# Chunk rotors from the times by ScalarE, block 5 unsummed, and a tail split by parity

## The edit

The product of time and frequency for the chunk rotors is no longer written to PSUM by VectorE. ScalarE computes the whole turns straight from `t_row`, one 128x128 operation a block, and VectorE forms the fraction as times by frequency less whole turns, one operation a block, all ahead of the first key fraction. ScalarE takes over the frequencies' scaling and one cast of `xpd`. The load of the last piece of `w_k` goes ahead of `w_v_t`, and its cast ahead of whole(2). The probed rows of block 5 are not summed by GpSimd: TensorE projects cosine and sine rows one after the other, after the parts of block 7. The sum of block 6 and its projection are done by parity, as are the gates. The copy of the parts goes ahead of the root, the reciprocal behind the last sum, the squares ahead of key_trig(7), and GpSimd does the even gate.

```diff
+UNSUMMED = (5,)
-            sp.dma_start(wvt[:, :, :], ...).then_inc(s_wvt, 16)
             sp.dma_start(piece(wk_in, 2), piece(w_k, 2)).then_inc(s_wk[2], 16)
+            sp.dma_start(wvt[:, :, :], ...).then_inc(s_wvt, 16)
# GpSimd
             def sum_probed(c):
+                if c in UNSUMMED:
+                    return
                 pool.wait_ge(s_aprobe, c + 1)
-                nc.gpsimd.tensor_tensor(rows[:, COS, :], rows[:, COS, :], rows[:, SIN, :], ALU.add).then_inc(s_asummed, 1)
+                for cols in (slice(0, T),) if c < CB - 2 else (slice(0, L), slice(L, T)):
+                    nc.gpsimd.tensor_tensor(rows[:, COS, cols], rows[:, COS, cols], rows[:, SIN, cols], ALU.add).then_inc(s_asummed, 1)
...
+            pool.wait_ge(s_silu, 2)
+            nc.gpsimd.tensor_tensor(parity(gt[:, :, :], EVEN), parity(gt[:, :, :], EVEN), parity(inv_sqrt_t..., EVEN), ALU.mult).then_inc(s_gate[EVEN], 1)
# VectorE
-            def rotor_turns(g):
...
+            def chunk_r(g):
+                for c in blocks_of(g):
+                    dve.wait_ge(s_chunk_n, c + 1)
+                    cols = slice(PH_END + c * NL, PH_END + (c + 1) * NL)
+                    fractions = nc.vector.scalar_tensor_tensor(rot_r[:, cols], ps_times, freq_turns[:, c:c + 1], rot_n[:, cols], ALU.mult, ALU.subtract)
+                fractions.then_inc(s_rr, 1)
             def split_sums(a):
-                dve.wait_ge(s_tr_pd, a + 1)
-                nc.vector.tensor_copy(xpd[0][:, cols], ps_tiles[a]).then_inc(s_pdhi, 1)
+                if a == 0:
+                    dve.wait_ge(s_tr_pd, 1)
+                    nc.vector.tensor_copy(xpd[0][:, cols], ps_tiles[a]).then_inc(s_pdhi[0], 1)
...
-            nc.vector.tensor_scalar(freq_turns[:, :], par[:, FREQ], 1.0 / TWO_PI, None, ALU.mult).then_inc(s_freq, 1)
-            rotor_turns(1)
             rotor_r(0)
             rotor_abs()
...
-            rotor_turns(2)
-            coefficients()
+            chunk_r(1)
+            chunk_r(2)
             for n, e in enumerate((ODD, EVEN)):
                 dve.wait_ge(s_xhi, n + 1)
                 nc.vector.tensor_tensor(tiles_of(xnT[1], e), ...).then_inc(s_xlo, 1)
-            rotor_turns(3)
-            rotor_r(1)
+            coefficients()
+            chunk_r(3)
             for n, e in enumerate((ODD, EVEN)):
                 dve.wait_ge(s_n, n + 1)
                 first_fraction(e)
...
-                if c == 7:
-                    dve.wait_ge(s_heps, 1)
-                    nc.vector.reciprocal(h_rinv[:, :], h_rms[:, 2, :]).then_inc(s_rinv, 1)
                 scan_assoc(c)
...
-                if c == 0:
-                    rotor_r(2)
-                    rotor_r(3)
...
+            dve.wait_ge(s_heps, 1)
+            nc.vector.reciprocal(h_rinv[:, :], h_rms[:, 2, :]).then_inc(s_rinv, 1)
             odd_rows = assoc[:, (CB - 1) % NP, :, ODD, :]
...
-            dve.wait_ge(s_gate, R)
             dve.wait_ge(s_out, 1)
             for e in (EVEN, ODD):
+                dve.wait_ge(s_gate[e], (1, 2)[e])
# ScalarE
+            def chunk_n(g):
+                if g == 1:
+                    act.wait_ge(s_trow, 1)
+                for c in blocks_of(g):
+                    nc.scalar.mul(rot_n[:, PH_END + c * NL:PH_END + (c + 1) * NL], t_row[:, :], freq_turns[:, c:c + 1]).then_inc(s_chunk_n, 1)
             def silu():
                 act.wait_ge(s_down, 1)
                 act.wait_ge(s_rinv, 1)
-                for r in range(R):
+                for r in (0, 2, 1, 3):
                     nc.scalar.activation(gt[:, r, :], ps_ff[0][:, r * DM:(r + 1) * DM], ACT.Silu, scale=h_rinv[:, r:r + 1]).then_inc(s_silu, 1)
-                for r in range(R):
-                    act.wait_ge(s_silu, r + 1)
-                    nc.scalar.mul(gt[:, r, :], gt[:, r, :], inv_sqrt_t[:, r:r + 1]).then_inc(s_gate, 1)
+                for n, r in enumerate((1, 3)):
+                    act.wait_ge(s_silu, n + 3)
+                    nc.scalar.mul(gt[:, r, :], gt[:, r, :], inv_sqrt_t[:, r:r + 1]).then_inc(s_gate[ODD], 1)
...
+            act.wait_ge(s_par, 16)
+            nc.scalar.mul(freq_turns[:, :], par[:, FREQ], 1.0 / TWO_PI).then_inc(s_freq, 1)
+            act.wait_ge(s_freq, 1)
+            chunk_n(1)
             rotor_n(0)
-            rotor_n(1)
             rotor_trig(0)
             k_high(0)
+            chunk_n(2)
+            chunk_n(3)
...
             whole(1)
+            act.wait_ge(s_tr_pd, 2)
+            nc.scalar.copy(xpd[0][:, L:T], ps_tiles[1]).then_inc(s_pdhi[1], 1)
             rotor_abs(1)
             rotor_trig(1)
+            k_high(2)
             whole(2)
             key_trig(1)
             outer_scaled(0)
-            k_high(2)
-            rotor_n(2)
-            rotor_n(3)
             for c in range(CB):
...
+                if c == 5:
+                    for r in range(1, R):
+                        squares(r)
                 if c + 2 < CB:
                     key_trig(c + 2)
...
                 if c == 5:
-                    for r in range(1, R):
-                        squares(r)
                     part_weights(7)
                 if c == 6:
                     act.wait_ge(s_trig, through(CB - 1))
                     nc.scalar.copy(ps_probe, trig[:, (CB - 1) % NT, :, 0:L]).then_inc(s_probe, 1)
+                    act.wait_ge(s_parts, CB)
+                    nc.scalar.copy(parts[:, :, :].rearrange("p n m -> p (n m)"), ps_parts).then_inc(s_copied, 1)
                     act.wait_ge(s_hss, R)
                     nc.scalar.activation(h_rms[:, 1, :], h_sum[:, :], ACT.Sqrt, scale=1.0 / FF).then_inc(s_hroot, 1)
                     act.wait_ge(s_hroot, 1)
                     nc.scalar.activation(h_rms[:, 2, :], h_rms[:, 1, :], ACT.Identity, bias=RMS_EPS).then_inc(s_heps, 1)
-                    act.wait_ge(s_parts, CB)
-                    nc.scalar.copy(parts[:, :, :].rearrange("p n m -> p (n m)"), ps_parts).then_inc(s_copied, 1)
             silu()
# TensorE
+            def project_parity(c, e):
+                if c in UNSUMMED:
+                    pe.wait_ge(s_aprobe, c + 1)
+                else:
+                    pe.wait_ge(s_asummed, sum(b not in UNSUMMED for b in range(c + 1)) + (c == CB - 2 and e == ODD))
+                return project_assoc(c, e, assoc[:, c % NP, :, e, :], 2 if c in UNSUMMED else 1)
+            def project_probed(c):
+                project_parity(c, EVEN)
+                project_parity(c, ODD).then_inc(s_passoc, 1)
...
-            pe.wait_ge(s_rx, 4)
+            pe.wait_ge(s_rr, 4)
             values(0)
...
-                if c == 1:
-                    pe.wait_ge(s_rr, 4)
-                if 0 < c < CB - 1:
-                    project_summed(c - 1)
+                if 0 < c < CB - 2:
+                    project_probed(c - 1)
...
                 if c:
                     for p in POSITION_AT[c - 1][1:] if c == 6 else POSITION_AT[c - 1]:
                         project_parts(p)
+                if c == CB - 2:
+                    project_probed(c - 1)
...
             for r in range(R):
                 spread(r)
+            project_parity(CB - 2, EVEN)
             pe.wait_ge(s_last, 1)
             project_assoc(CB - 1, EVEN, last, 2)
-            project_summed(CB - 2)
+            project_parity(CB - 2, ODD)
             pe.wait_ge(s_last, 3)
             project_assoc(CB - 1, ODD, assoc[:, (CB - 1) % NP, :, ODD, :], 1).then_inc(s_out, 1)
```

More of the change, by code:

```diff
@@ L170, in build @@
         ps_back = [b.rearrange("p (a l) -> p a l", l=NL) for b in ps_ff]
-        ps_turns = (ps_pd, ps_share, ps_parts, ps_total)
-        ps_times = ps_v[:, 0:NL]
+        ps_phases, ps_times = ps_pd[:, 0:PH_END], ps_v[:, 0:NL]
         ps_out = ps_total.rearrange("p (r m) -> p r m", m=DM)
@@ L178, in build @@
         s_stats, s_aggr, s_veps, s_rstd, s_q = (sem(n) for n in ("stats_done", "aggr_done", "var_eps_done", "rstd_done", "q_steps"))
-        s_xn, s_tr_xn, s_tr_pd, s_xhi, s_xlo, s_pdhi, s_pdlo = (sem(n) for n in ("xn_done", "xn_transposed", "xn_sums_transposed", "xnT_hi", "xnT_lo", "xpd_hi", "xpd_lo"))
+        s_xn, s_tr_xn, s_tr_pd, s_xhi, s_xlo, s_pdlo = (sem(n) for n in ("xn_done", "xn_transposed", "xn_sums_transposed", "xnT_hi", "xnT_lo", "xpd_lo"))
+        s_pdhi = [sem(f"xpd_hi_{n}") for n in range(2)]
         s_wkhi, s_wklo, s_wvhi, s_wvlo = (sem(n) for n in ("w_k_hi", "w_k_lo", "w_v_hi", "w_v_lo"))
-        s_tps, s_freq, s_rx, s_rn, s_rr, s_rabs, s_rsin, s_rot, s_coef = (sem(n) for n in ("t_row_in_psum", "freq_turns_done", "rotor_turns", "rotor_n", "rotor_r", "rotor_abs", "rotor_sin", "rotor_done", "coef_done"))
+        s_tps, s_freq, s_rx, s_chunk_n, s_rn, s_rr, s_rabs, s_rsin, s_rot, s_coef = (sem(n) for n in ("t_row_in_psum", "freq_turns_done", "phase_turns", "chunk_n", "rotor_n", "rotor_r", "rotor_abs", "rotor_sin", "rotor_done", "coef_done"))
         s_wlag, s_wpart, s_lag, s_lagged = (sem(n) for n in ("w_lag_done", "w_part_done", "lag_done", "lags_copied"))
```

(36 more changed lines are left out.)

## The program it belongs to

```python
xn = _layernorm(x)                                   # 512 x 128
k = exp(1j * 10.0 * (xn @ Wk)); v = xn @ Wv          # 512 x 1024
rotors = exp(1j * (t[:, None, None] * freqs))        # t = 0..511
k_shifted = roll(k, 1, axis=1); k_shifted[:, 0] = 0
out_pos   = real(cumsum(v * rotors) * conj(rotors)) / sqrt(t + 1)
out_assoc = real(cumsum(v * conj(k_shifted)) * k) / sqrt(t + 1)
s = (out_pos * gate[:, 0] + out_assoc * gate[:, 1]) @ Wo
# ternary_linear: weights to -1, 0, 1; the input divided by its root mean square
g = silu(ternary_linear(gelu(ternary_linear(xn, w_up)), w_down))
out = x + s * g
```

## The kernel as it stood

| | before |
|---|---|
| time, median of 3 runs (us) | 74.27 (73.83 to 80.29) |
| profiled execution: its own time, and span of its slowest core (us) | 73.61, 71.9 |
| spans of the 8 cores (us) | 70.7 to 71.9 |
| mean granted TensorE clock, by core | 0.984 to 1.000 |
| busy: PE, DVE, ACT, POOL (us) | 60.6, 60.8, 58.4, 58.4 |
| chain of waits: ACT, PE, DVE, DMA | 29%, 25%, 19%, 11% |

### One profiled run, no edit

The page is one execution under the profiler, slowest core; times in us unless marked ns, Lnnn a source line. Parts: engine busy times, 40 slices in busy tenths (PEclk is TensorE's granted clock), DMA queues, the critical chain, the costliest instruction groups (busy, mean ns, idle before and its releaser), DMA issues.

```text
span 71.9 us, 1153 instructions; the slowest of 8 cores (70.7 to 71.9 us)
## 1 busy us (share of the span) xinstructions
PE 60.6 (84%) x305; PEld 45.1 (63%) x305; DVE 60.8 (85%) x143; ACT 58.4 (81%) x148; POOL 58.4 (81%) x66
## 2 busy tenths in 40 slices
PE   3999699479999995999999999997899959789500
PEld 1334366256675792989549868994599939489400
DVE  3089949999999999989999999999989999699350
ACT  3405548939999999999999989999999989999100
POOL 6909649997999999999998799999999989990000
PEclk9999999999999999999999999999999999999997
DMA  0519799981000000000000000000000000000013
GB/s 0 155 36 182 138 270 219 306 266 41 0 5 0 0 14 0 0 0 0 0 0 0 0 0 5 0 0 0 9 0 0 5 0 0 0 0 0 0 36 109
DMA packets 4326, 3.23 MB, mean 45 GB/s; under 512 B 352, under 2 KB 3680, under 8 KB 4320
## 3 DMA queue, kind: packets, MB, share of 16 engines
q1 hardware_dynamic: 4176, 3.15, 16.9%
q10 hardware_dynamic: 144, 0.02, 0.2%
HBM read 2.90 MB, written 0.26 MB: 44 GB/s over the span
## 4 chain that ended last, share of the span: by engine, by line
ACT 29%; PE 25%; DVE 19%; DMA 11%; issue 9%; SPq 1%; DVEq 0%; ACTq 0%
DMA wv_in<-w_v_dram 7%; PE psum L795 7%; ACT w_part L599 6%; PE psum L737 6%; PE psum L781 5%; DMA xt<-x_dram 4%; ACT h_sq L623 4%; DVE assoc L383 3%; PE psum L833 3%; ACT hT L627 3%; DVE turn_r L336 3%; PE psum L773 2%; PE psum L812 2%; ACT outer L592 2%; DVE psum L376 2%
## 5 line engine op out<-in xcount | busy, mean ns | idle before, releaser
L279 POOL TENSOR_TENSOR assoc<-assoc,trig 128x1024 f32<-128x1024 f32 x7 | 16.6, 2376 | 1.0 <-DVE assoc L388 0.9
L267 POOL TENSOR_TENSOR turned<-pos_s,rot 128x512 f32<-128x512 f32 x8 | 10.2, 1278 | 0.3
L599 ACT ACTIVATE w_part<-wo,coef 128x128 f32<-128x128 f32 x32 | 10.2, 422 | 0.0
L383 DVE TENSOR_TENSOR_SCAN assoc<-psum,assoc 128x255 f32<-128x255 f32 x16 | 10.0, 668 | 0.0
L285 POOL TENSOR_TENSOR assoc<-assoc 128x512 f32<-128x512 f32 x7 | 9.0, 1279 | 0.5
L773 PE MATMUL psum<-w_part,y 128*128 128x256 f32 x32 | 8.2, 385 | 0.9 <-POOL y L274 0.9
L781 PEld LDWEIGHTS psum<-wo,assoc 128*128 128x128 f32 x60 | 8.0, 196 | 0.4
L781 PE MATMUL psum<-wo,assoc 128*128 128x128 f32 x60 | 8.2, 280 | 0.0
L730 PE MATMUL psum<-warm_pe 128*128 128x512 bf16 x16 | 6.1, 562 | 1.2 <-DVE warm_pe L442 1.2
L376 DVE SCALAR_TENSOR_TENSOR psum<-psum,par,trig 128x512 f32<-128x512 f32 x8 | 6.0, 756 | 0.8 <-ACT trig L577 0.2
L773 PEld LDWEIGHTS psum<-w_part,y 128*128 128x128 f32 x32 | 5.6, 190 | 1.6 <-POOL y L274 1.1
(11 more groups left out here) (139 smaller groups left out, 171.6 us busy)
## 6 DMA issues: line engine op xcount, KB each, us to landing
wv_in<-w_v_dram SPq DMA_DIRECT2D x2, 256.0 KB, 6.1
wo<-w_o_dram SPq DMA_DIRECT2D x2, 256.0 KB, 7.3
wvt<-w_v_t_dram SPq DMA_DIRECT2D x1, 512.0 KB, 9.4
xt<-x_dram SPq DMA_DIRECT2D x1, 256.0 KB, 2.9
wk_in<-w_k_dram SPq DMA_DIRECT2D x1, 256.0 KB, 9.5
wu_in<-w_up_t_dram SPq DMA_DIRECT2D x1, 256.0 KB, 7.1
wd_in<-w_down_t_dram SPq DMA_DIRECT2D x1, 256.0 KB, 7.2
out_dram<-res SPq DMA_DIRECT2D x2, 128.0 KB, 2.2
```

The costliest lines, as they stand in the source:

```text
L267: nc.gpsimd.tensor_tensor(turned[:, :, :, :], pos_s[:, c % 2, :, :].unsqueeze(2).broadcast_to((P, 2, 2, NL)), chunk_rotors(c).unsqueeze(1) ...
L279: nc.gpsimd.tensor_tensor(rows, rows, trig[:, c % NT, :, :], ALU.mult).then_inc(s_aprobe, 1)
L383: nc.vector.tensor_tensor_scan(row, ps_assoc[:, j, 0:L - 1], row, 0.0, ALU.add, ALU.add).then_inc(s_ascan, 1)
L599: nc.scalar.mul(w_part[:, c, n, :], wo[:, c, :], coef[:, c, n:n + 1]).then_inc(s_wpart, 1)
```

## Measured

Slower: a run takes 1.2% more time than it did.

| | before | after |
|---|---|---|
| time, median (us) | 74.13 (6 runs) | 74.82 (6 runs) |
| ratio of after to before | 1 | 1.0118, 95% interval 1.0079 to 1.0158 |
| profiled execution: its time, span of its slowest core (us) | 73.61, 71.9 | 74.76, 73.0 |
| busy: PE, DVE, ACT, POOL (us) | 60.6, 60.8, 58.4, 58.4 | 61.7, 60.6, 60.7, 57.9 |
| first key fraction by VectorE starts, 8 cores (us) | 9.65 to 10.84 | 11.19 to 11.48 |

The kernel is slower by 1.2%. The first gate operation is VectorE's multiplication of the output sum by the gate, at the end. The last two lines of the table, read from the timelines of all cores, already split the loss: the pipeline starts later on every core, and takes 0.4 us more from its start to its end.

What follows compares the result with a forecast made beforehand. Bounds: TensorE's gapless stretch released by VectorE's fraction(2), and a tail hanging on ScalarE's late copy of the parts. The front gains nothing, the tail 1.15 us; taking 1.1 from about 73.9 gives 72.8 us, range 71.7 to 74.0.

Steps and rivals of the forecast that it cites:

- within 2%: Whole kernel: the time stays within 2% of before, chance 0.63; faster by over 2% had 0.3, slower 0.07.
- only 0.96 us was idle: Ahead of the first fraction: VectorE's idle time there, into which all eight new rotor operations move.
- about 0.2 us late: Start of the pipeline: the first fraction comes about 0.2 us late, with the eight operations ahead of it.
- The eight new fractions: VectorE's rotors ahead of the first fraction: eight operations of about 0.30 us each in a row, 2.4 us.
- TensorE enters its gapless stretch when it did: From 17.31 us: fraction(2) also needs whole(2), so TensorE starts its gapless stretch unchanged, nothing gained.
- VectorE's lighter loop: VectorE loses 1.5 us of products and 1.4 of 1.6 of old fractions; less work, but nothing gained.
- 1.15 us less: Tail: VectorE's last addition ends near 66.0, the output is ready two products later, at 66.45 instead of 67.6.
- The parts were to be copied at about 61.8 us: Tail, ScalarE: the parts are copied at about 61.8 instead of 63.1 us, so their spread leaves the path.
- the added products of block 5: Tail: TensorE pays 8 more products, 1.1 us, in its former wait; GpSimd saves a 1.27 us sum.
- That the Silu table would be loaded ahead of the reciprocal: Tail, ScalarE: load precedes the reciprocal at 64.9 us, silu starts at once, the even gate ends near 66.4.
- The way named as the strongest to the other side: Eight operations delay first fractions over 0.5 us, Silu load waits, even gate ends 67.7, tail gives nothing: 74.4 us.

## Looking back

### Why the prediction was wrong

The forecast was 72.8 us, 1.1 less than the 73.9 that it took for the kernel before; 74.82 was measured, a ratio of 1.0118 (1.0079 to 1.0158). That the time stayed within 2%, which was held the likeliest, came about by none of the steps forecast.

The main cause of the loss is that VectorE's three coefficient operations, moved behind the low part of `xnT`, now meet GpSimd's computation of the low part of `w_k`, and one of them is held until it ends: the three take 1.1 to 1.4 us, for work of 0.35, on every core, ahead of the first key fraction on which the whole pipeline hangs. With these operations alone put back ahead, the kernel took 74.0 us (ratio 1.0007, 0.9970 to 1.0045); with the order kept and their gates read from PSUM, 74.17 (1.0019, 0.9980 to 1.0058); with only the tail put back (the sums of blocks 5 and 6, the copy, the squares, the reciprocal and the gates) and all that stands ahead of the loop left as changed, the loss stayed (1.0102, 1.0045 to 1.0159).

The Trainium skill, "SBUF — State Buffer", section "SBUF: two separate sides", says that VectorE and GpSimd share a pair of ports under an exclusive lock: of a VectorE operation with two SBUF inputs and a GpSimd operation that reads SBUF, the one that starts first has the pair to its end, and the other is blocked. The trace agrees: 0.91 us with two SBUF inputs beside the low part of `w_k`, 0.16 with one.

Point by point:

- Ahead of the first fraction "only 0.96 us was idle", so that it was expected "about 0.2 us late": this step failed, and the term that it left out is the moved coefficients, put at no cost. The first fraction came 0.64 us late on the slowest core and 1.4 on the middle one. The eight new fractions cost 2.2 us, near the 2.4 summed, but the coefficients lengthened by 0.5 to 0.75 us against the 0.63 that they took before. With them put back ahead, the slowest core started no later than before (10.73 against 10.84 us) and the middle one 0.5 later. I put this 0.5 down to the eight fractions, which at the forecast 2.4 us replaced only 1.9 us of work there (1.5 for the products of time and frequency, 0.4 for one old fraction). Nor was there slack to fill: the idle 0.96 us was that of one core whose `w_v` came late, while on core 0 of the same execution the first fraction, at 9.67 us, followed VectorE's own work without a wait.
- "TensorE enters its gapless stretch when it did", because it also hangs on ScalarE's whole turns: this step failed. It entered at 17.77 us instead of 17.31. ScalarE was no bound of its own, as it waited 1.06 us for the first fraction itself. The late start went through to the end nearly whole: wherever the clock stayed up, a core needs 56.6 to 57.2 us from its first fraction to VectorE's first multiplication by the gate (but for three cores that lost time elsewhere), whenever that fraction comes.
- VectorE's lighter loop was to bring nothing. With the old tail it brought about 0.2 us (56.6 instead of 56.8 us), which the late start hid.
- "1.15 us less" in the tail: this step failed as well. The parts were to be copied at about 61.8 us, so that their spread leaves the path, the added products of block 5 to fit in a wait of TensorE, and the output to follow VectorE's last addition by two products. With all ahead of the loop as before and the new tail, VectorE's last addition ended at 65.89 us, as forecast (66.0), but the output was ready at 67.93 instead of 66.45. The copy ended at 62.54, as it needs the products of block 7's parts, and these ended at 62.39 in the kernel before already, which the forecast overlooked. From these products on TensorE has no wait left: in the kernel after it streams without a gap for 7.13 us (1.10 for the parts of block 7, 1.88 for the unsummed block 5, 1.79 for the spread, 2.37 for the last two blocks), and VectorE waits 1.92 us for it. The price of the added products was not the fault: with block 5 summed the stream was 6.21 us, 0.9 shorter, against the 1.1 forecast; their place was. In that kernel the new tail had a ratio of 1.0011 (0.9972 to 1.0049), no gain.
- That the Silu table would be loaded ahead of the reciprocal was read from the start of the kernel, where a load began while the memset that its activation waits for was running. It was wrong here: ScalarE sat 0.72 us idle and started the load only behind the reciprocal, and the even gate ended at 68.44 us instead of 66.4. It was not yet what ended the kernel after, as TensorE ended at 68.76; with all ahead of the loop as before and block 5 summed again it was, at 67.31 us against 67.12.
- The way named as the strongest to the other side was late first fractions, by the eight operations, and a Silu load that waits, so that the tail gives nothing. Both came, and it was taken for the less likely way. But the lateness of the slowest core came from the coefficients, and the tail gave nothing because of TensorE's stream, so that its price, 74.4 us against 74.82, was near in part by luck. In the first profile a lower clock adds to it: the way from the first fraction to the multiplication by the gate took 57.2 us with a granted clock down to 0.81, and 56.8 in another profile of the same kernel without. In that other set of runs the clock stayed up and the ratio was 1.0184 (1.0104 to 1.0263), so the clock does not explain the loss.

### What to carry to other kernels

Before moving a VectorE operation, look what GpSimd does at its new place: with two SBUF operands it can be held for the whole of a GpSimd operation, and no wait shows, only its length. Read idle time that is to be filled from all cores: the slowest core has waits that the others lack, and they become the slowest. In a tail, sum the whole stream of each engine from its last release, and look at what released it, before taking a wait off another engine's path.

### What the runs showed of the hardware

- A VectorE operation of 16 columns on two SBUF operands took 0.91 us beside a GpSimd operation of 1.01 us that had started 0.13 us earlier, and 0.16 with one operand in PSUM. When the coefficients started 0.01 us ahead of GpSimd, on core 3 of the kernel with only the tail put back, all three ran at 0.17 to 0.18, and GpSimd's operation took 1.20 us instead of 1.01. Whichever came first held the other. (The first fraction of that core was late all the same, at 11.52 us, as `w_v` came late there.)
- The granted clock of TensorE fell to 0.81, between its two levels of 1.2 and 2.4 GHz, in the first profile after the change: at about 23 us on all cores, on the slowest after TensorE had been busy without a gap from 17.8, and it rose at about 32 us on the four cores of one die and at about 38 on the other four. The cores' means over the span were 0.946 to 0.976 in all six runs of that set. The same kernel had means of 0.983 to 1.000 in the four runs of a later set. The Trainium skill, "TensorE: Matmul & The Clock Gate", section "Seeing it yourself", names a state of 13/16 into which a peak-current limit takes a whole die; the value and the dies in step agree. Why it came in one set only was not tried and stays open.
